# An attention stage whose scores run five units ahead of the context instead of four, with query work moved to other steps

### What is the reference?

```python
b, s, _ = x.shape                       # 2, 512; 16 heads of 128, 64 latents
latents = x @ W_down.T
keys = latents @ W_uk.T
values = latents @ W_uv.T
q = (x @ W_q.T).reshape(b, s, h, dh).transpose(0, 2, 1, 3)
...
scores = jnp.einsum('bhqd,bhkd->bhqk', q, k) / jnp.sqrt(jnp.float32(dh))
causal = jnp.tril(jnp.ones((s, s), dtype=bool))
scores = jnp.where(causal, scores, -jnp.inf)
attn = jax.nn.softmax(scores, axis=-1)
ctx = jnp.einsum('bhqk,bhkd->bhqd', attn, v)
ctx = ctx.transpose(0, 2, 1, 3).reshape(b, s, h * dh)
return ctx @ W_o.T
```

### What was edited?

Scores (TensorE) and row maxima (VectorE) are made for unit j+5 in step j. On ScalarE the two copies of the queries of a pair, which stood between the exponential and the high part of steps 7 and 2, stand behind the high part of steps 5 and 10. The query pieces move from steps 4 to 6, 9, 10 and 1 to steps 3 to 5 and 8 to 10, with steps of their own for the first pair. The loops of TensorE and ScalarE over the pairs, of which the first six pairs ran as a hardware loop of two turns, are written out in full.

```diff
+    SCORES_LEAD = 5
-    QUERY_PIECES = {4: (2, 0, 0, 2), 5: (2, 0, 2, 4), 6: (2, 0, 4, 6),
-                    9: (2, 1, 0, 2), 10: (2, 1, 2, 4), 1: (1, 1, 4, 6)}
+    QUERY_PIECES = {3: (2, 0, 0, 2), 4: (2, 0, 2, 4), 5: (2, 0, 4, 6),
+                    8: (2, 1, 0, 2), 9: (2, 1, 2, 4), 10: (2, 1, 4, 6)}
+    FIRST_PIECES = {1: (1, 1, 0, 3), 2: (1, 1, 3, 6), 4: (2, 0, 0, 3), 5: (2, 0, 3, 6),
+                    8: (2, 1, 0, 2), 9: (2, 1, 2, 4), 10: (2, 1, 4, 6)}
...
@@ SyncE
-                if i + 1 < NP:
+                if 0 < i < NP - 1:
                     move_queries(i + 1, 0)
...
                 sp.dma_start_transpose(far_pT, far_parts).then_inc(far_turned, 16)
+                if i == 0:
+                    move_queries(1, 0)
...
@@ GpSimd, split_second_queries
                 pool.wait_ge(u_taken, i)
+                pool.wait_ge(u_lo, i * 2 + 1)
...
@@ ScalarE
-            def attention_step(i, r, j):
+            def attention_step(i, j):
                 if not beyond(i, j + 3):
-                    exponent(i, r, j + 3)
-                if j == 7 and not beyond(i + 2, 0):
-                    split_queries(i + 2, 0)
-                if j == 2 and not beyond(i + 1, 0):
-                    take_queries(i + 1)
+                    exponent(i, j + 3)
                 if not beyond(i, j + 2) and (j + 2) % UNITS != AFAR:
                     split(i, j + 2)
+                if i == 0 and j == 2:
+                    take_queries(1)
+                if j == 5 and not beyond(i + 2, 0):
+                    split_queries(i + 2, 0)
+                if j == 10 and not beyond(i + 2, 0):
+                    take_queries(i + 2)
...
-            with act.Fori(0, NP // TURN) as turn:
-                for r in range(TURN):
-                    for j in range(1, UNITS + 1):
-                        attention_step(turn * TURN + r, r, j)
-            for i in range(NP // TURN * TURN, NP - 1):
+            for i in range(NP - 1):
                 for j in range(1, UNITS + 1):
-                    attention_step(i, i, j)
+                    attention_step(i, j)
...
@@ VectorE
-                if not beyond(i, j + 4):
-                    row_max(i, j + 4)
-                if j == 7 and not beyond(i + 2, 0):
+                if not beyond(i, j + SCORES_LEAD):
+                    row_max(i, j + SCORES_LEAD)
+                if j == 6 and not beyond(i + 2, 0):
                     split_queries(i + 2, 0)
...
             row_max(0, 3)
+            row_max(0, 4)
             split_queries(1, 0)
...
@@ TensorE
-                ahead, t, first, until = QUERY_PIECES[j]
+                ahead, t, first, until = (QUERY_PIECES if i else FIRST_PIECES)[j]
...
-                    pe.wait_ge(u_lo, (i + 2) * 2 + 1)
+                    pe.wait_ge(u_lo, (i + ahead) * 2 + 1)
...
-            def attention_step(i, r, j):
-                if not beyond(i, j + 4):
-                    scores(i, r, j + 4)
-                if j in QUERY_PIECES:
+            def attention_step(i, j):
+                if not beyond(i, j + SCORES_LEAD):
+                    scores(i, j + SCORES_LEAD)
+                if j in (QUERY_PIECES if i else FIRST_PIECES):
                     piece_of_queries(i, j)
...
-            scores(0, 0, 3)
+            scores(0, 3)
+            scores(0, 4)
             pe.wait_ge(lat_ready, 1)
             pe.wait_ge(m_lo, 4)
-            pe.wait_ge(u_lo, 3)
-            queries(1, 1, 0, 4)
-            attention_step(0, 0, 0)
-            with pe.Fori(0, NP // TURN) as turn:
-                for r in range(TURN):
-                    for j in range(1, UNITS + 1):
-                        attention_step(turn * TURN + r, r, j)
-            for i in range(NP // TURN * TURN, NP - 1):
+            attention_step(0, 0)
+            for i in range(NP - 1):
                 for j in range(1, UNITS + 1):
-                    attention_step(i, i, j)
+                    attention_step(i, j)
```

More of the change, by code:

```diff
@@ L81, in bass_macaron_moe_mla_moe @@
     LAT_BANK = [2, 1]
-    FIRST_QUERY_BANK = [4, 0]
+    FIRST_QUERY_BANK = {(0, 0): 4, (0, 1): 0}
     OUT_BANK = [2, 0, 1, 7, 3, 2, 5, 4]
@@ L312, in turned, with score_bank, query_bank @@
             return sum(k % UNITS != AFAR for k in range(j + 1))
-        def score_bank(r, j):
-            return bank[(r + j) % TURN]
+        def score_bank(i, j):
+            return bank[(i * UNITS + j) % TURN]
+        def query_bank(i, t):
+            return bank[FIRST_QUERY_BANK.get((i, t), QUERY_BANK)]
         def beyond(i, j):
-            return isinstance(i, int) and i * UNITS + j >= NP * UNITS
+            return i * UNITS + j >= NP * UNITS
         @block.sync
@@ L623, in take_queries, with exponent @@
                 act.wait_ge(u_ps, i * 2 + 2)
-                nc.scalar.copy(u_raw[:, :], bank[QUERY_BANK][:, :]).then_inc(u_taken, 1)
+                nc.scalar.copy(u_raw[:, :], query_bank(i, 1)[:, :]).then_inc(u_taken, 1)
             def split_queries(i, t):
-                if not (isinstance(i, int) and i == 0):
+                if i > 0:
                     act.wait_ge(u_moved[t], i * 64)
-                if not (isinstance(i, int) and i < 2):
+                if i > 1:
                     act.wait_ge(u_lo, i * 2)
                 act.wait_ge(u_ps, i * 2 + (t + 1))
-                nc.scalar.copy(stage[:, 0, tokens(t)], bank[FIRST_QUERY_BANK[t] if isinstance(i, int) and i == 0 else QUERY_BANK][:, :]).then_inc(u_hi, 1)
-            def exponent(i, r, j):
+                nc.scalar.copy(stage[:, 0, tokens(t)], query_bank(i, t)[:, :]).then_inc(u_hi, 1)
+            def exponent(i, j):
                 u = j % UNITS
@@ L642, in exponent @@
                     cols = slice(at, at + P * (q + 1))
-                    last = nc.scalar.activation(far_prob[:, cols] if u == AFAR else prob[:, u % 2, cols], score_bank(r, j)[:, cols], ACT.Exp,
+                    last = nc.scalar.activation(far_prob[:, cols] if u == AFAR else prob[:, u % 2, cols], score_bank(i, j)[:, cols], ACT.Exp,
                                                 bias=nmax[:, u, n:n + 1], scale=-1.0)
@@ L675, in _ @@
             split_fold(2)
-            exponent(0, 0, 0)
-            exponent(0, 0, 1)
+            exponent(0, 0)
+            exponent(0, 1)
             split_fold(3)
             split(0, 0)
-            exponent(0, 0, 2)
+            exponent(0, 2)
             split_queries(1, 0)
-            attention_step(0, 0, 0)
-            with act.Fori(0, NP // TURN) as turn:
-                for r in range(TURN):
-                    for j in range(1, UNITS + 1):
-                        attention_step(turn * TURN + r, r, j)
-            for i in range(NP // TURN * TURN, NP - 1):
+            attention_step(0, 0)
+            for i in range(NP - 1):
                 for j in range(1, UNITS + 1):
-                    attention_step(i, i, j)
+                    attention_step(i, j)
             for j in range(1, UNITS - 2):
-                attention_step(NP - 1, NP - 1, j)
+                attention_step(NP - 1, j)
             def split_last_context(b):
@@ L889, in split_queries @@
                 dve.wait_ge(u_hi, i * 2 + (t + 1))
-                nc.vector.tensor_tensor(stage[:, 1, tokens(t)], bank[FIRST_QUERY_BANK[t] if isinstance(i, int) and i == 0 else QUERY_BANK][:, :], stage[:, 0, tokens(t)],
+                nc.vector.tensor_tensor(stage[:, 1, tokens(t)], query_bank(i, t)[:, :], stage[:, 0, tokens(t)],
                                         ALU.subtract).then_inc(u_lo, 1)
@@ L1224, in queries @@
             def queries(i, t, first=0, until=len(QUERY_TERMS)):
-                dst = bank[FIRST_QUERY_BANK[t] if isinstance(i, int) and i == 0 else QUERY_BANK]
+                dst = query_bank(i, t)
                 for n in range(first, until):
@@ L1241, in piece_of_queries, with scores @@
                 if first == 0 and t == 1:
-                    pe.wait_ge(u_lo, (i + 2) * 2 + 1)
+                    pe.wait_ge(u_lo, (i + ahead) * 2 + 1)
                 queries(i + ahead, t, first, until)
-            def scores(i, r, j):
+            def scores(i, j):
                 u = j % UNITS
@@ L1249, in scores @@
                     pe.wait_ge(u_moved[first_use[u]], i * 64 + 64 * (j // UNITS + 1))
-                if not (isinstance(i, int) and i == 0 and j < TURN):
+                if not (i == 0 and j < TURN):
                     pe.wait_ge(prob_ready, i * UNITS + (j - TURN + 1))
-                dst = score_bank(r, j)
+                dst = score_bank(i, j)
                 for n, (b, q, at) in enumerate(HEAD_UNITS[u % HU]):
@@ L1262, in transposes @@
                 pe.wait_ge(prob_ready, i * UNITS + (j + 1))
-                if not (isinstance(i, int) and i == 0 and j < 2):
+                if not (i == 0 and j < 2):
                     pe.wait_ge(pTlo_ready, i * TURNED + turned(j - 2))
@@ L1332, in _ @@
             for j in range(2):
-                scores(0, 0, j)
+                scores(0, j)
```

(17 more changed lines are left out.)

### What does the profiler show before the change?

One profiled execution on the slowest core, in us unless ns is written; L12 is line 12 of the kernel. 1 busy time (PEld: TensorE's weight loads), 2 busy tenths in 40 slices (PEclk: granted clock), 3 DMA queues, 4 the chain that ended last, 5 costly groups with the idle time before them and its releaser, 6 DMA issues.

```text
span 240.8 us, 6921 instructions
## 1 busy us (share of the span) xinstructions
PE 226.4 (94%) x2440; PEld 162.5 (67%) x2460; DVE 196.5 (82%) x591; ACT 155.1 (64%) x309; POOL 116.4 (48%) x179
## 2 busy tenths in 40 slices
PE   8799999999599999999999999999989999999995
PEld 2555469946377676776775867767767888865474
DVE  3988799987669989989899898998999637368793
ACT  2667873855378778787887788878878500344660
POOL 8342776692124676647746676468472400300320
PEclk9999999999889999999999999999999999999999
DMA  6999974011121418338264173432724140000005
GB/s 227 273 384 313 184 140 90 4 44 43 35 55 48 87 32 115 80 80 98 44 131 87 34 121 65 93 88 50 124 46 90 32 58 0 3 0 1 3 1 174
DMA packets 51587, 21.53 MB, mean 89 GB/s; under 512 B 42268, under 2 KB 51304, under 8 KB 51304
## 3 DMA queue, kind: packets, MB, share of 16 engines
q1 hardware_dynamic: 50360, 20.01, 38.1%
q10 hardware_dynamic: 1200, 1.18, 1.4%
HBM read 7.55 MB, written 1.05 MB: 36 GB/s over the span
## 4 chain that ended last, share of the span: by engine, by line
PE 38%; DVE 32%; issue 12%; ACT 10%; POOL 4%; DMA 1%; ACTq 1%; DVEq 0%; POOLq 0%
PE bank L1067 12%; DVE bank L901 11%; PE bank L1360 8%; DVE pT_lo L908 6%; ACT prob L643 4%; PE bank L1175 3%; ACT pT_hi L649 3%; DVE nmax L901 3%; PE bank L1258 2%; DVE craw L916 2%; PE bank L1266 2%; POOL wo_lo L466 2%; PE bank L1285 2%; DMA X<-in_L_attn_x_dram 1%; PE bank L1229 1%
## 5 line engine op out<-in xcount | busy, mean ns | idle before, releaser
L643 ACT ACTIVATE prob<-bank,nmax 128x384 f32<-128x384 f32 (+3 forms) x120 | 57.1, 517 | 24.5 <-DVE nmax L901 24.4
L901 DVE CUSTOM_DVE_ANT_0 bank<-bank,maskneg 128x384 f32<-128x384 f32 (+3 forms) x128 | 60.6, 506 | 1.9 <-PE bank L1258 1.9
L908 DVE TENSOR_TENSOR pT_lo<-bank,pT_hi 128x512 f16<-128x512 f32 x72 | 49.1, 681 | 9.9 <-ACT pT_hi L649 9.9
L649 ACT CAST pT_hi<-bank 128x512 f16<-128x512 f32 x72 | 42.9, 595 | 5.2 <-PE bank L1266 5.0
L1266 PE MATMUL bank<-ident,prob 128*128 128x128 f32 x288 | 45.9, 282 | 0.1
L1285 PEld LDWEIGHTS bank<-lat,pT_hi 128*128 128x128 f16 x288 | 26.8, 96 | 21.9 <-DVE pT_lo L908 16.5
L1285 PE MATMUL bank<-lat,pT_hi 128*128 128x65 bf16 x288 | 34.4, 194 | 3.8 <-DVE pT_lo L908 3.1
L478 POOL TENSOR_TENSOR cst<-craw,rsum 128x256 f32<-128x256 f32 x30 | 18.4, 612 | 38.2 <-DVE rsum L921 38.2
L1258 PE MATMUL bank<-latT_lo,wqo 128*128 128x384 bf16 (+3 forms) x128 | 34.4, 302 | 0.9
L1286 PE MATMUL bank<-lat,pT_hi 128*128 128x64 bf16 x288 | 34.3, 196 | 0.0
L1287 PE MATMUL bank<-lat,pT_lo 128*128 128x65 bf16 x288 | 34.0, 193 | 0.0
(11 more groups left out here) (192 smaller groups left out, 502.3 us busy)
## 6 DMA issues: line engine op xcount, KB each, us to landing
wqo<-stage SPq DMA_DIRECT2D x64, 64.0 KB, 2.0
wqo<-in_L_attn_W_o_dram SPq DMA_DIRECT2D x2, 1024.0 KB, 6.5
wqo<-in_L_attn_W_q_dram SPq DMA_DIRECT2D x1, 2048.0 KB, 13.1
out_dram<-X SPq DMA_DIRECT2D x8, 128.0 KB, 1.8
X<-in_L_attn_x_dram ACTq DMA_DIRECT2D x1, 512.0 KB, 6.4
cT<-in_L_attn_W_uk_dram SPq DMA_DIRECT2D x1, 512.0 KB, 15.1
cT<-in_L_attn_W_uv_dram SPq DMA_DIRECT2D x1, 512.0 KB, 10.2
cT<-in_L_ffn_w_dram SPq DMA_DIRECT2D x1, 384.0 KB, 4.6
```

The source lines that it names most:

```text
L643: last = nc.scalar.activation(far_prob[:, cols] if u == AFAR else prob[:, u % 2, cols], score_bank(r, j)[:, cols], ACT.Exp, bias=nmax[:, u ...
L649: nc.scalar.copy(pT_hi[:, j % 2, :], bank[3 + j % 2][:, :]).then_inc(pThi_ready, 1)
L901: last = nc.vector.tensor_tensor_reduce(out=src[:, at:at + P * (q + 1)], in0=src[:, at:at + P * (q + 1)], in1=maskneg[:, SEQ - P * (q + 1) ...
L908: nc.vector.tensor_tensor(pT_lo[:, j % 2, :], bank[3 + j % 2][:, :], pT_hi[:, j % 2, :], ALU.subtract).then_inc(pTlo_ready, 1)
```

### How long did it take before?

| | before |
|---|---|
| time, median of 3 runs | 242.39 us (241.07 to 242.46) |
| profiled execution: its own time | 242.55 us |
| profiled execution: span | 240.8 us |
| TensorE (PE) busy | 226.4 us (94%) |
| VectorE (DVE) busy | 196.5 us (82%) |
| ScalarE (ACT) busy | 155.1 us (64%) |
| GpSimd (POOL) busy | 116.4 us (48%) |
| mean granted TensorE clock | 0.993 of full speed |

### Faster or slower?

The kernel now needs 1.5% more time.

| | before | after |
|---|---|---|
| time, median | 242.43 us (241.07 to 244.18, 4 runs) | 246.09 us (245.44 to 246.26, 4 runs) |
| profiled execution: its own time | 242.55 us | 246.26 us |
| profiled execution: span | 240.8 us | 243.7 us |
| mean granted TensorE clock | 0.993 | 1.0 |

The changed kernel takes 1.0149 times as long, with a 95% interval of 1.0103 to 1.0194.

A forecast was written before the change was run, and what follows sets the result against it. The prediction took two-step loops between engines, with no engine always full, to set the attention stage's pace; 242.4 + 2.4 (six pairs with pieces) - 1 (last two pairs) gave about 244 us, range 237.5 to 249.

The forecast's parts named there:

- The mechanism: Attention stage: scores five ahead over three banks wait for the exponential two ahead, closing a TensorE-ScalarE loop of 2.9 us.
- the two waits that the lead was to remove: Attention stage: ScalarE's 24.4 us for row maxima and VectorE's 9.9 us for the high part; most of both should go.
- The length of one turn: ScalarE's part of the new loop: copy 0.48, exponential 0.71, two handovers estimated at 0.15, together 1.35 us.
- TensorE's half: TensorE's part of the new loop, scores to end of transposes: 1.98 us with a query piece, 1.55 without.
- the even units go round it five times in a pair: New attention-stage loop: five turns 14.5 us, three pieces 1.3, one query copy 0.48, so 16.3 us a pair against 15.90.
- the forecast 1: Last two pairs of the attention stage: without query pieces their loop is 14.5 us, giving back perhaps 1 us.
- its strongest rival: Transposes hand over sooner, loop about 15.2 us a pair, VectorE's waits go, kernel 237.5 us; faster by over 1%: 0.31.

### Why was the prediction right, and where its terms were off?

The forecast was 244 us, in a range of 237.5 to 249, with "slower by over 1%" a little ahead of the other outcomes (0.35 against 0.34 and 0.31). The kernel takes 246.09 us, 1.5% more than before. The mechanism was right, but the nearness of the number is in part luck: the forecast loss was 1.6 us, the measured one 3.7 between medians and about 4.8 at the same clock, and a missed gain at the start hid part of a loss per pair that was forecast at less than half its size.

**The main cause was the one named.** A unit is up to 512 score columns, and each step handles one unit at each station. With three score banks, scores five units ahead wait for the exponential two units ahead, which follows the high part of the unit just transposed. So each of ScalarE's turns lies between TensorE's transposes and its next scores. Shown: with the lead of four put back and nothing else, the kernel takes 237.5 us, 8.6 less than the changed one, a pair takes 15.61 us instead of 16.98, and the scores' wait of 12.3 us for an exponential is gone. The Trainium skill, "TensorE: Matmul & The Clock Gate", section "Architectural detail: the array is 16× 32×32, not 1× 128×128", has ScalarE and VectorE as strict FIFO queues, while TensorE may pull weight loads ahead of matmuls in flight. For ScalarE the trace agrees: the exponential started at 124.96, behind a query copy that none of the scores needed, and putting ScalarE's two query copies ahead of the high part, with nothing else changed, took 5.6 us off.

**One of the two waits that the lead was to remove stayed.** The prediction said that an earlier maximum should remove most of two waits. One went: ScalarE's for the row maxima, 24.4 us to 2.5. The other, VectorE's for the high part, rose from 9.9 to 12.3 us, as the high part now waits 29.6 us for transposes that come late.

**The length of one turn was right.** Predicted: 1.35 us from the end of the transposes to the scores without a copy, with 0.15 of it an estimate for two handovers. In the kernel after, one set of transposes ends at 111.97 and the scores that wait for this turn start at 113.39: 1.42. With a copy it is 123.96 to 125.81, or 1.85; of this the two handovers are 0.04 (to the high part at 124.00) and 0.15 (from the exponential's end at 125.66). TensorE's half, a step without a piece, was put at 1.55 and is 1.44 (108.83 to 110.27). The piece, estimated at 0.4, is 0.43.

**The failed step is "the even units go round it five times in a pair", with three pieces and one copy.** It followed one parity only, the units with an even number: 16.3 us a pair, 0.4 more than before. The measured path crosses between even and odd units in TensorE's queue. In place of five turns it makes three through ScalarE, 4.99 us with both query copies in them, and spends the other 11.99 us on seven steps of TensorE, five of them with a piece. A pair takes 16.98 us, 1.08 more than before. Over five pairs' intervals the loss is 5.5 us, and 0.5 in the next, which still has three pieces: 6.0 in all, where the forecast had 0.4 for each of six, or 2.4. With both copies put ahead of ScalarE's high part a pair took 16.07, with the pieces put ahead of the scores as well 15.64.

**A second term was missing: the start.** The change also moves the first four matmuls of the second pair's queries, and with them a wait for VectorE, from before the stage into its first steps (the waits from 60 to 75 us of the kernel before have TensorE 2.9 us there, those of the kernel after none). The first reciprocal comes 2.58 us sooner. Of this 1.22 is a dip of TensorE's clock in the profiled execution of before, which no execution of the changed kernel shows (below), and about 1.4 the work moved; both hid part of the loss. The last interval of a pair gave back 0.89 us, near the forecast 1.

**The rest.** Writing out the loops was counted as nothing; done alone, it gave 242.91 us, ratio 1.0029 [0.999, 1.0069]. The forecast named as its strongest rival that the transposes hand over sooner than their modelled ends. They do not: ScalarE's high part starts 0.04 us after the modelled end at 123.96. The Trainium skill, "Perfetto Trace Analysis", section "Tensor Engine Instruction (MATMUL, LD_WEIGHTS)", says that TensorE's end times are estimated, not observed; here the estimate agrees with the engine that waits on it.

**What the other parts of the change did.** With the lead of four they make a kernel of 237.5 us, 1.8% faster than before. Of the 5.1 us between the medians about 1.3 are the clock dip that it no longer has. Another 2.9 are the copies behind the high part: put ahead of it again, the kernel took 240.42 us. The start was not tried apart, but the first reciprocal places it: 72.09 us against 74.45 in the kernel with only its loops written out, both at full clock, so about 2.4 us. That is more than the sum leaves, so the new steps of the pieces and copies, taken alone, cost time: with the copies ahead of the high part and the lead of four a pair takes 16.10 us against 15.90 before, about 1.3 us over the stage. A fourth score bank, which should take the wait itself away, was not tried: the kernel's eight banks are all in use (three for scores, two for transposes, two for contexts, one for queries), and both contexts need 2 x 4 x 65 = 520 columns, more than the 512 that the kernel gives a bank. About 0.8 us of the 3.7 us between the two profiled executions' own times lies outside their spans and stays unexplained.

### What carries over to other kernels?

Raising the lead without adding buffers did not loosen this pipeline; it moved the wait. Compute lead minus buffers, here 4 - 3 = 1 before and 5 - 3 = 2 after: each one more means that the first stage waits for a later item, one closer to its own. Then list every instruction that then stands between that item's release and its use, on all in-order engines, for both parities together. Whether a side job belongs ahead of or behind a stage depends on which engine waits there: the same swap of two ScalarE copies was worth 5.6 us one way with a lead of five and 2.9 us the other way with a lead of four.

### What did the hardware show that was not expected?

The profiled execution of the kernel before has a dip of the granted clock just ahead of the attention stage, after 5 us in which TensorE was busy for only 2.05. The columns are the stretch in us from the start, its length, the busy time of TensorE, its weight loads, VectorE, ScalarE and GpSimd, then the granted clock, the DMA share and GB/s. Before, then the kernel with only its loops written out, then the changed kernel:

```profile
60.00:65.00 5.00, 2.05 (x14) 0.98 (x11) 3.35 (x11) 2.50 (x6) 1.24 (x2) 0.98 0.12 29
65.00:70.00 5.00, 4.95 (x45) 3.87 (x45) 2.79 (x8) 2.36 (x5) 0.00 (x0) 0.68 0.39 80
```

```profile
60.00:65.00 5.00, 2.05 (x16) 1.05 (x14) 3.42 (x11) 2.58 (x6) 1.31 (x2) 1.00 0.11 26
65.00:70.00 5.00, 5.00 (x78) 4.35 (x77) 3.53 (x11) 3.69 (x8) 0.47 (x1) 1.00 0.38 79
```

```profile
60.00:65.00 5.00, 3.69 (x36) 2.37 (x35) 5.00 (x18) 3.69 (x8) 1.28 (x2) 1.00 0.38 78
```

The mean of 0.68 is part of the stretch at 1.2 GHz and part at 2.4. The second kernel was idle just as long before it (2.05 us busy of 5) and kept the full clock, and it reaches its first reciprocal 1.22 us sooner. So the same idle stretch costs about 1.2 us in some executions and nothing in others.

It is not only chance between two profiles, though. Beside the experiments the kernel before ran 38 times: 16 executions with a granted clock of 0.999 or 1.0 took 241.12 to 241.49 us, and 22 with 0.986 to 0.993 took 242.45 to 243.91. With only its loops written out, 7 of 10 executions had such a lower clock. Of the 42 executions of the six kernels with the changed start, where TensorE is busier in that stretch (3.69 us of 5 after the change), one had it, and its profile has the dip elsewhere, from 5 to 15 us. So the changed start very likely takes the dip away, though no run changed the start alone and only one profile shows where the kernel before has it. A comparison of medians counts this in favour of the change; what the change costs otherwise is seen at the same clock, 246.09 us against about 241.3.
